# A gate's second product moved from VectorE to GpSimd, in a fused transformer layer

### What is the reference?

```python
x = x + attn(layernorm(x), Wq, Wk, Wv, Wo, lambda_q1, lambda_k1, lambda_q2, lambda_k2, gamma)
h = layernorm(x)
h1 = einsum('bsd,hd->bsh', h, ternary(w1))
h3 = einsum('bsd,hd->bsh', h, ternary(w3))
g  = silu(h1) * h3                      # the gate
x = x + einsum('bsh,dh->bsd', g, ternary(w2))
```

### What was edited?

The product with job B's half is taken off VectorE. ScalarE copies that half, times 0.125, out of PSUM into a new buffer `linear` (in the slot after B), GpSimd multiplies it with `gate` (two slots after B), ScalarE makes the high f16 half three slots after B (it was one), and GpSimd the low half four slots after (it was two). `gate` and `linear` have two buffers each. The six blocks stand four slots apart throughout, where two of the gaps were six. The time that the model of the banks gives a B tile goes from 1.5 to 1.4 slots, so the banks are dealt anew. The last batch keeps its blocks two slots apart.

```diff
-A_AT = (35, 39, 45, 49, 53, 59)
-B_AT = (37, 43, 47, 51, 55, 61)
+A_AT = (35, 39, 43, 47, 51, 55)
+B_AT = (37, 41, 45, 49, 53, 57)
...
-        "B": 1.5, "DN": 2.5}
+        "B": 1.4, "DN": 2.5}
...
-        gate = sb("gate", [HB, T], F32)
+        gate = sb("gate", [HB, 2, T], F32)
+        linear = sb("linear", [HB, 2, T], F32)
...
+            def copy_linear(b, m):
+                act.wait_ge(post_ready, NREADY * b + POST_READY["B", m] + 1)
+                wait(act, gated, NB * b + m - 1)
+                act.activation(linear[:, m % 2, :], job_bank("B", m, b)[0:HB, :], ACT.Copy, scale=0.125).then_inc(b_used, 1)
+
             def g_high(b, m):
-                act.wait_ge(post_used, NPOST * b + POST_USED["B", m] + 1)
+                act.wait_ge(gated, NB * b + m + 1)
                 act.copy(gT[:, 0, m, :], g[:, m % 2, :]).then_inc(ghi_done, 1)
...
                         elif name == "A":
                             tanh(i - 1, n)
+                        elif name == "B":
+                            copy_linear(i - 1, n)
...
-                    for cat, name, n in jobs_at(t - 1, i):
+                    for cat, name, n in jobs_at(t - 3, i):
                         if name == "B" and post:
                             g_high(i - 1, n)
...
-            def gate_b(b, m):
-                dve.wait_ge(post_used, NPOST * b + POST_USED["A", m] + 1)
-                dve.wait_ge(post_ready, NPOST * b + POST_USED["B", m] + 1)
-                wait(dve, glo_done, NB * b + max(m - 1, 0))
-                dve.scalar_tensor_tensor(out=g[:, m % 2, :], in0=gate[:, :], scalar=0.125,
-                                         in1=job_bank("B", m, b)[0:HB, :], op0=ALU.mult,
...
+            def gate_linear(b, m):
+                pool.wait_ge(post_used, NPOST * b + POST_USED["A", m] + 1)
+                pool.wait_ge(b_used, NB * b + m + 1)
+                if m == 0:
+                    pool.wait_ge(pre_ready, NPRE * min(b + 2, B - 1) + 2)
+                wait(pool, ghi_done, NB * b + m - 1)
+                wait(pool, glo_done, NB * b + m - 1)
+                pool.tensor_tensor(g[:, m % 2, :], gate[:, m % 2, :], linear[:, m % 2, :], ALU.mult).then_inc(gated, 1)
...
                     if t % 8 == 3 and (att if k >= 2 else post):
                         out_normalise(*job_batch("att", "OT", k, i))
                     for cat, name, n in jobs_at(t - 2, i):
+                        if name == "B" and post:
+                            gate_linear(i - 1, n)
+                    for cat, name, n in jobs_at(t - 4, i):
                         if name == "B" and post:
                             g_low(i - 1, n)
```

More of the change, by code:

```diff
@@ L145 @@
 POST_USED = ({("AT", n): n for n in range(2)} | {("OP", n): 2 + n for n in range(2)} | {("X2T", n): 4 + n for n in range(2)}
-             | {("A", m): 6 + 2 * m for m in range(NB)} | {("B", m): 7 + 2 * m for m in range(NB)})
-NPRE, NPOST = len(PRE_USED), len(POST_USED)
+             | {("A", m): 6 + m for m in range(NB)})
+POST_READY = POST_USED | {("A", m): 6 + 2 * m for m in range(NB)} | {("B", m): 7 + 2 * m for m in range(NB)}
+NPRE, NPOST, NREADY = len(PRE_USED), len(POST_USED), len(POST_READY)
 def job_batch(cat, name, k, i):
@@ L304, in build @@
         tanh_done = sem("tanh_done")
+        b_used = sem("b_used")
+        gated = sem("gated")
         ghi_done = sem("ghi_done")
@@ L342, in released @@
                 return down_used, NT * b + n + 1
+            if name == "B":
+                return b_used, NB * b + n + 1
             if (name, n) in PRE_USED:
@@ L707, in copy_attnT @@
             def copy_attnT(b, c):
-                act.wait_ge(post_ready, NPOST * b + POST_USED["AT", c] + 1)
+                act.wait_ge(post_ready, NREADY * b + POST_READY["AT", c] + 1)
                 act.copy(attn_parts[:, 0, c, :], banks[BANK["AT", c]][:, :]).then_inc(attn_high, 1)
             def x2_high(b, c):
-                act.wait_ge(post_ready, NPOST * b + POST_USED["X2T", c] + 1)
+                act.wait_ge(post_ready, NREADY * b + POST_READY["X2T", c] + 1)
                 act.copy(x2T[:, 0, c, :], job_bank("X2T", c, b)[:, :]).then_inc(x2h_done, 1)
             def tanh(b, m):
-                act.wait_ge(post_ready, NPOST * b + POST_USED["A", m] + 1)
+                act.wait_ge(post_ready, NREADY * b + POST_READY["A", m] + 1)
                 if m >= 2:
@@ L842, in residual @@
             def residual(b, h):
-                dve.wait_ge(post_ready, NPOST * b + POST_USED["OP", h] + 1)
+                dve.wait_ge(post_ready, NREADY * b + POST_READY["OP", h] + 1)
                 if h == 0:
@@ L857, in gate_a @@
             def gate_a(b, m):
-                dve.wait_ge(post_used, NPOST * b + POST_USED["A", m])
                 dve.wait_ge(tanh_done, NB * b + m + 1)
-                dve.scalar_tensor_tensor(out=gate[:, :], in0=th[:, m % 2, :], scalar=1.0,
+                wait(dve, gated, NB * b + m - 1)
+                dve.scalar_tensor_tensor(out=gate[:, m % 2, :], in0=th[:, m % 2, :], scalar=1.0,
                                          in1=job_bank("A", m, b)[0:HB, :], op0=ALU.add,
-                                         op1=ALU.mult).then_inc(post_used, 1)
-            def gate_b(b, m):
-                dve.wait_ge(post_used, NPOST * b + POST_USED["A", m] + 1)
-                dve.wait_ge(post_ready, NPOST * b + POST_USED["B", m] + 1)
-                wait(dve, glo_done, NB * b + max(m - 1, 0))
-                dve.scalar_tensor_tensor(out=g[:, m % 2, :], in0=gate[:, :], scalar=0.125,
-                                         in1=job_bank("B", m, b)[0:HB, :], op0=ALU.mult,
                                          op1=ALU.mult).then_inc(post_used, 1)
@@ L915, in iteration @@
                                 gate_a(i - 1, n)
-                        for cat, name, n in jobs_at(t - 1, i):
-                            if name == "B":
-                                gate_b(i - 1, n)
                     if down:
@@ L1143, in out_normalise @@
                 if q == 0:
-                    wait(pool, post_ready, NPOST * (b - 1) + POST_USED["AT", 1] + 1)
+                    wait(pool, post_ready, NREADY * (b - 1) + POST_READY["AT", 1] + 1)
                 pool.wait_ge(o_rms_done, 8 * b + q + 1)
```

### Where does the old version spend its time?

The page is one execution under the profiler, slowest core; times in us unless marked ns, Lnnn a source line. Parts: engine busy times, 40 slices in busy tenths (PEclk is TensorE's granted clock), DMA queues, the critical chain, the costliest instruction groups (busy, mean ns, idle before and its releaser), DMA issues. The chain is left out here.

```text
span 989.0 us, 18254 instructions
## 1 busy us (share of the span) xinstructions
PE 864.9 (87%) x6150; PEld 323.1 (33%) x6150; DVE 870.8 (88%) x1658; ACT 731.0 (74%) x1379; POOL 605.4 (61%) x1110
## 2 busy tenths in 40 slices
PE   4249988999989998999999998999999998999837
PEld 2102222233333432433333332443333333333324
DVE  4998999798999999999999999999999999998224
ACT  2107898688878787779878787879878887879602
POOL 1102974588557875688568864788558865446632
PEclk9656999799999998999999999999999999999968
DMA  6320022003020122003020122012020221000000
GB/s 194 105 66 2 25 95 77 2 2 104 27 65 3 54 87 73 5 13 118 23 66 2 55 87 75 2 55 87 19 59 2 87 66 44 3 23 2 23 21 22
DMA packets 41918, 47.93 MB, mean 48 GB/s; under 512 B 3894, under 2 KB 34402, under 8 KB 41826
## 3 DMA queue, kind: packets, MB, share of 16 engines
q1 hardware_dynamic: 41826, 46.76, 14.8%
HBM read 29.45 MB, written 17.30 MB: 47 GB/s over the span
## 5 line engine op out<-in xcount | busy, mean ns | idle before, releaser
L791 DVE TENSOR_REDUCE row_max<-bank 128x1 f32<-128x512 f32 x1024 | 647.3, 682 | 41.5 <-PE bank L521 39.8
L661 ACT ACTIVATE probs<-bank 128x512 f32<-128x512 f32 x1024 | 560.3, 601 | 101.7 <-PE bank L511 94.3
L532 PE MATMUL o_bank<-probs,v_sb 128*17 128x512 f32 x2048 | 280.6, 621 | 1.0 <-ACT o_sb L684 1.0
L511 PE MATMUL bank<-q_stack,k_stack 32*128 32x512 f16 x1024 | 253.4, 397 | 24.7 <-DVE row_max L791 15.4
L521 PE MATMUL bank<-k_stack,q_stack 32*128 32x512 f16 x1024 | 222.1, 403 | 34.0 <-DVE row_max L791 24.5
L521 PEld LDWEIGHTS bank<-k_stack,q_stack 32*128 32x128 f16 x1024 | 52.7, 91 | 276.4 <-ACT probs L661 137.9
L590 PE MATMUL bank<-x2T,t 128*114 128x512 f16 x384 | 104.4, 401 | 6.1 <-DVE x2T L854 1.5
L1138 POOL TENSOR_TENSOR o_rms<-o_ms,minus_half 128x8 f32<-128x8 f32 x64 | 106.5, 1665 | 5.0
L511 PEld LDWEIGHTS bank<-q_stack,k_stack 32*128 32x128 f16 x1024 | 64.1, 91 | 82.1 <-DVE row_max L791 40.7
L1119 POOL TENSOR_SCALAR o_mul<-o_scaled,neg_lam 128x128 f32<-128x128 f32 x64 | 39.1, 611 | 81.3 <-DVE o_scaled L817 81.2
L1153 POOL TENSOR_TENSOR gT<-x1n,gT 114x512 f16<-114x512 f32 x48 | 55.5, 1156 | 50.3 <-ACT gT L724 50.0
(11 more groups left out here) (119 smaller groups left out, 994.0 us busy)
## 6 DMA issues: line engine op xcount, KB each, us to landing
q_stack<-stack_q SPq DMA_DIRECT2D x64, 128.0 KB, 2.2
k_stack<-stack_k SPq DMA_DIRECT2D x64, 128.0 KB, 2.3
x_pre<-in_x SPq DMA_DIRECT2D x8, 512.0 KB, 4.0
stack_q<-parts SPq DMA_DIRECT2D x8, 512.0 KB, 2.8
stack_k<-parts SPq DMA_DIRECT2D x8, 512.0 KB, 3.2
q_stack<-max_rows SPq DMA_DIRECT2D x256, 2.0 KB
x_res<-in_x SPq DMA_DIRECT2D x8, 512.0 KB, 4.1
out<-x SPq DMA_DIRECT2D x8, 512.0 KB, 3.4
```

Of the source, the lines that this page charges most:

```text
L511: pe.matmul(bank[:, :], k_stack[rows, q, chunk * P:chunk * P + P], q_stack[rows, q, :], start=True, stop=True).then_inc(st_ready, 1)
L532: mm = pe.matmul(o_bank[32 * slot:32 * slot + VD + 1, :], v_sb[:, b % 2, c, head, :], probs[:, q % 2, c, slot, :], start=(c == 0), stop=(c ...
L661: act.activation(probs[:, q % 2, chunk, 2 * pair + j, :], banks[BANK["ST", 16 * q + n]][:, :], ACT.Exp, scale=exp_unit).then_inc(exp_done, 1)
L791: dve.tensor_reduce(row_max[:, q % 2, m // 2, max_slot(m, j):max_slot(m, j) + 1], banks[BANK["S", 16 * q + 2 * m + j]][:, :], AX.X, ALU.ma ...
```

### How fast was the old version?

| | |
|---|---|
| time, median of 3 | 990.25 us (988.83 to 991.49) |
| profiled execution, its time / its span | 990.89 us / 989.0 us |
| TensorE matmul busy | 864.9 us, 87% |
| VectorE busy | 870.8 us, 88% |
| ScalarE busy | 731.0 us, 74% |
| GpSimd busy | 605.4 us, 61% |
| gate, first product (L860, VectorE) | 48 x 680 ns |
| gate, second product (L868, VectorE) | 48 x about 679 ns |
| high half of g (L724, ScalarE) / low half (L1153, GpSimd) | 618 ns / 1156 ns each |

### What happened to the run time?

Run time went up by 11.9%.

The changed kernel takes 1106.83 us (median; 1103.18 to 1110.55) beside 989.54 us for the kernel before: ratio 1.1189, 95% interval 1.1148 to 1.123. It is 117 us slower.

What follows compares the result with a forecast made beforehand. The prediction took VectorE as fullest (114.89 of 120 us), but ScalarE's stalls behind GpSimd's order as deciding: 990 + 78 stalls - 10 absorption - 12 relief + 3 last batch = 1049 us, range 1018 to 1075 us.

Steps and rivals of the forecast that it cites:

- Collision of blocks 2, 4 and 6 with the normalisation, 21 waits of 3.7 us each, 78 us: GpSimd's product in slots 43, 51 and 59 queues behind the head normalisation; ScalarE stalls 3 to 4 us each, 78 us.
- Three stalls per iteration: ScalarE waits for GpSimd's product three times in each of seven iterations, for linear blocks at slots 41, 49 and 57.
- 10 us absorbed by buffers: Of the 78 us of stalls, 10 us come off for absorption; the buffers were said to absorb little.
- 12 us of VectorE's relief kept: Of at most 28 us taken off VectorE over seven iterations, about 12 us shorten the time; most falls into the stalls.
- 0.7 us for ScalarE's copy and 1.2 us for GpSimd's product: Sizes of the added work: a copy of about 0.7 us on ScalarE, a product of 1.2 us on GpSimd.
- 3 us more for the last batch: The last batch's blocks gain a step across GpSimd, adding 3 us.

### Why was the prediction right in direction and wrong in size?

The main cause of the loss is the one that the prediction named: the second product of the gate stands behind a head normalisation of 6.7 us in GpSimd's order, ScalarE asks for it in the middle of its exponentials, and TensorE and VectorE stop behind ScalarE. ScalarE's idle time before the cast rose from 2.2 to 101.9 us. Putting the product ahead of the normalisation, and nothing else, took the kernel from 1106.8 to 1011.2 us; with the cast one slot later as well it took 992.3 us, against 988.3 us for the kernel before.

Point by point:

- **Collision of blocks 2, 4 and 6 with the normalisation, 21 waits of 3.7 us each, 78 us: right.** The 21 waits measured 80.7 us, 3.8 us each (1.1 to 5.0 us). The Trainium skill, page "PSUM — Partial Sum Buffer", section "Engine vs sequencer instructions", says that the queues of ScalarE, VectorE and GpSimd are strictly first in, first out. By that rule a finished input doesn't let the product pass; the trace agrees, as a product whose inputs were ready at 655.8 us starts at 662.87 us, behind the last step of a normalisation.
- **Three stalls per iteration: wrong, there are four in six of the seven iterations.** Only products that share a slot with a normalisation were counted. Block 1 has none in its slot 39 (of an iteration's 64), but the one of slot 35 begins late: in the trace before, GpSimd is still at the low halves of the rotary work for the next batch until 567.7 us, 0.8 us after the first gate of that iteration has started on VectorE, and only then takes up the normalisation. Its 6.7 us reach past the point where the cast now asks. That is 2.9 us in each of six iterations, 17 us. The seventh has no next batch and so no rotary work, and there block 1 doesn't wait at all. The low half of block 1 then runs late and pushes the normalisation ahead of block 2. A busy GpSimd carries a delay on to the slots behind it, and the slot numbers of the program don't show it. This is the first step of the sum that failed.
- **10 us absorbed by buffers: wrong sign.** No absorption shows. Each us of ScalarE's waiting that an edit took away gave more than 1 us: 1.24 us with the product ahead of the normalisation (77.0 us of waiting, 95.7 us of time), 1.31 us with the cast later as well (87.5 and 114.6), and 2.5 us with the cast later alone (9.8 and 24.5). Part of the surplus is the clock. TensorE stands still in such a wait, the granted clock falls (0.69 and 0.63 in the 10 us in and behind one), and the same 6150 matmuls take 893.4 us for 864.9 us. Over 200 to 900 us the granted clock was 0.91 for 0.98. The prediction had no term for this.
- **12 us of VectorE's relief kept: wrong as well, none shows.** VectorE had 31.9 us less to do and stood idle 117 us more before its row maxima (39.8 to 156.8 us). The relief itself is real: with the second product on VectorE cut to an eighth of its columns, and nothing moved, the kernel took 959.9 us, 28.4 us less.
- **0.7 us for ScalarE's copy and 1.2 us for GpSimd's product: near.** They took 0.60 us and 1.26 us (medians). The page "GPSIMD Engine Reference" of the Trainium skill, section 3.1, gives about 2.6 cycles per element at 1.2 GHz for such a product; an estimate from that page is 1.1 us for 512 columns, and the trace's 1.26 us decides.
- **3 us more for the last batch: too small.** From its first tanh to the end of the span it is 29.1 us for 23.1 us, 6 us more, as GpSimd's product and low half now set its pace. The 4.0 us of waiting there are part of it.

With those corrections the sum nearly closes: 989.5 us and 102 us of waiting (the last batch's 4 us among them) are 1091.5 us, and nothing comes off for absorption or relief. Of the 15 us up to 1106.8 us, some 4 us are what the places and banks cost alone and 2 us are the rest of the last batch. The other 9 us are left for the slower clock behind the waits and what else a standstill costs; no run separates these. Of the 58 us that the forecast of 1049 us fell short, the uncounted block 1 is 17 us, the two amounts taken off are 22 us, and the last batch and the 21 waits are 3 us each.

The new places of the six blocks and the PSUM banks dealt anew, alone, with both products on VectorE, gave 992.4 us, 0.5% over the kernel before. They carry little of the loss.

Why does the repaired order (the product ahead of the normalisation, the cast one slot later), at 992.3 us, keep nothing of the 28 us? It is best laid beside the kernel with the places and banks alone, which takes 992.4 us. Their traces show three things.

- In the 16 slots behind block 1, VectorE is full with the places alone (25.78 of 25.93 us) and ScalarE is full in the repaired order (24.43 of 24.46 us). The copy that the change adds makes ScalarE the limit, and 1.5 us per iteration is all that the relief gives there. With the relief alone these slots take 23.5 us.
- In the five slots around block 1, where a wait of 1.8 us is left, the repaired order takes 9.6 us for 8.1 us, which takes the 1.5 us back.
- From the last exponential to the end it takes 65.8 us for 59.2 us, 6.6 us more, while that last exponential ends 8.1 us earlier (924.7 us for 932.8 us).

So little of the relief is left where the blocks stand beside the attention, and the longer end of the last batch takes back what is left. This is read from the traces: no run takes the copy, or the last batch's longer end, away by itself, and which other slots gave the rest of the 8.1 us stays open. Moving the cast a further slot took the wait at block 1 away and made the kernel slower, 1000.0 us: ScalarE then idles in front of its copies (15.7 us in all), and the end gets longer by 3.6 us more.

### What carries over to other kernels?

When an operation moves to a less busy engine, its load is the small question. Ask what stands ahead of it in that engine's order, how late that engine already runs in that slot, and which engine will ask for the result from the middle of a queue that others live on. A long chain of small steps (here 6.7 us in 13 instructions) is a closed gate for whatever is queued behind it; put the short urgent operation first, and check that its asker doesn't feed the chain in turn. Count a stall of the engine that frees TensorE's banks in full, and add what the clock loses behind it. Look at the helpers too: an added copy can make the engine that does it the next limit. And at the end of the program, where no other work overlaps, the added steps lengthen the time outright.

### What did the runs show of the hardware?

- A wait of 5 us on ScalarE left TensorE with the granted clock at 0.69 and 0.63 of 2.4 GHz in the two windows of 5 us in which it fell and that followed, and eight matmuls of 512 columns took 1.91 us instead of 1.05 us. Over the whole kernel, with 30 waits of 0.6 to 5 us on ScalarE, the same matmuls took 28.5 us more.
- With about 29 us less work on VectorE and no new wait, the granted clock between 200 and 900 us was 1.00, not 0.98, and TensorE's busy time fell from 864.9 to 842.5 us.
- GpSimd's product of two f32 operands in SBUF, 114x512, took 1.26 us; VectorE's, with one operand in PSUM, took 0.68 us. VectorE's row maxima took 682 ns each in the kernel before and in the one after.
